# An attention step rebuilt ahead of a recurrent layer: projected block sums, transposed keys, wide rows made on TensorE

## The chip, the cores and the metric

The kernel runs on all 8 cores of one Trainium2 chip. Core 2b works on batch row b; the odd cores run the same program on zeros. The metric is the device time of the slowest core in microseconds (us).

## What is computed

For each batch row, x has T = 512 rows of D = 512 features. First an attention layer over 8 block sums, then a GRU over the 512 steps:

```
block_repr = x.reshape(8 blocks, 64, 512).sum(over the 64)
keys   = block_repr @ Wk.T ; keys = keys / sqrt(mean(keys^2) + eps) * rms_weight
scores = keys @ q ; attn = softmax(scores) ; attended = attn @ block_repr
y      = x + attended @ Wo.T           (the same row added to all 512 rows)
x1     = x + (y - mean) / sqrt(var + eps) * gamma + beta
out    = x1 + GRU(h0, x1)
```

(The reference takes its blocks from an input of 512 rows, so a block has 64 rows.)

## The kernel before

The engines' programs are written out by hand, each in its own order, and tied by semaphores. Everything in the attention step is float32.

**Loading.** SyncE's queue issues x tiles 0 and 2, then `wk_sb` and `wo_sb` (1 MB each, rows of 2 KB), then the four parts of `wih_sb` and of `whh_sb` (L267 to L273). ScalarE's queue issues x tiles 1 and 3, q and the rms weights broadcast to 8 partitions, h0 and the biases, and at the end beta and gamma, each broadcast to 128 partitions (L341 to L348).

**Attention.** TensorE warms up with `WARM[0]` = 26 products on a blank tile (`warm`, L681), then sums the blocks: for each x tile and each of the 4 feature chunks, the tile's 128x128 piece is the stationary operand and two selection columns stream (L690). VectorE copies the transposed sums to `brT` (L480). The keys are 4 products with `brT` stationary (8 columns) and `wk_sb` streaming in 512 columns (L697); they come out as 8 rows. ScalarE squares and sums them (L354), VectorE takes the product with q (L487), and after a root, a reciprocal and two small operations the 8 scores are widened and spread to 128 partitions by a product with the identity (L704). A softmax follows on VectorE and ScalarE (L499 to L507), then the weighted sum of the blocks (`wtd` L509, `att` L512, `att_b` L514), and last 4 products of `att_b` with `wo_sb` in 512 columns (L712). Each float32 product is two passes of TensorE, so the four of L712 show as 8 matmuls. Between the steps TensorE runs 4, 25, 18 and 40 warm-up products (`WARM[1]` to `WARM[4]`). GpSimd adds beta to x (`xb`, L288).

**Layer norm.** VectorE adds the projection to x (`summed`, L526), takes moments (L531, L534), normalizes (`normed`, L543 and L548); TensorE turns x1 (L721), ScalarE copies it out (L364).

**GRU.** Eight (segment, chunk) items per sweep and 12 sweeps; the first sweep multiplies x1T with `wih_sb` in float32 (L755), the others `whh16` with the states in float16 (L792). The first item needs x1T's first two tiles and all of `wih_sb`.

Of the kernel before, what the change touches and what calls it, by code (L numbers as in the profile page):

```python
# [20 lines left out]
P = 128  # L21
# [19 lines left out]
WARM = (26, 4, 25, 18, 40, 28)  # L41
# [6 lines left out]
def cond_resid_gru(nc, x, h0, q, rms_w, wkT, woT, ln_g, ln_b, w_ih, w_hh, b_ih, b_hh, out):  # L48
# [11 lines left out]
    with ExitStack() as ctx:  # L60
# [20 lines left out]
        q_b = sb("q_b", [SUM_BLOCKS, D])  # L81
        rw_b = sb("rw_b", [SUM_BLOCKS, D])
        wq_b = sb("wq_b", [SUM_BLOCKS, D])
# [7 lines left out]
        ones_row = sb("ones_row", [SUM_BLOCKS, P])  # L91
# [5 lines left out]
        junk = add[0:SUM_BLOCKS].rearrange("p (j s) t -> p j (s t)", j=2)  # L97
        brT = sb("brT", [P, C, SUM_BLOCKS])
        small = sb("small", [SUM_BLOCKS, 8])
        score_b = sb("score_b", [SUM_BLOCKS, P])  # L100
        soft = sb("soft", [P, 4, SUM_BLOCKS])
        softs = sb("softs", [P, 4])
        wtd = sb("wtd", [P, C, SUM_BLOCKS])
        att = sb("att", [P, C])
        att_b = sb("att_b", [P, C, P])
# [30 lines left out]
        def halves(t):  # L136
# [22 lines left out]
        (wk_in, wo_in, wih_in, whh_in, rows_in, norm_in, bias_in, id_zero, id_made, consts, q_made, br_done,  # L159
         br_ready, keys_done, key_sq, key_dot, key_rms, key_inv, score_made, score_wide, score_out, score_sb,  # L160
         top_made, low_made, exp_made, den_inv, attn_made, weighted, att_made, att_wide, proj_done, xb_ready, whh_diff_ready, steps_far, far_ready, far_within,
# [99 lines left out]
        with nc.Block() as block:  # L261

            @block.sync
            def _(sp):

                for n in range(0, N, 2):
                    sp.dma_start(x_sb[:, n, :], x[n * P:n * P + P, :]).then_inc(x_in[n], 16)  # L267
                sp.dma_start(wk_sb[:], wkT.rearrange("(c p) n -> p c n", p=P)).then_inc(wk_in, 16)
                sp.dma_start(wo_sb[:], woT.rearrange("(c p) n -> p c n", p=P)).then_inc(wo_in, 16)
# [9 lines left out]
            def _(pool):  # L279
# [5 lines left out]
                pool.wait_ge(norm_in, 32)  # L285
                for n in range(N):
                    pool.wait_ge(x_in[n], 16)
                    pool.tensor_tensor(xb[:, n, :], x_sb[:, n, :], beta_b[:], ALU.add).then_inc(xb_ready, 1)  # L288
# [50 lines left out]
            def _(act):  # L339
                for n in range(1, N, 2):  # L340
                    act.dma_start(x_sb[:, n, :], x[n * P:n * P + P, :]).then_inc(x_in[n], 16)  # L341
                act.dma_start(q_b[:], q.partition_broadcast(SUM_BLOCKS)).then_inc(rows_in, 16)
                act.dma_start(rw_b[:], rms_w.partition_broadcast(SUM_BLOCKS)).then_inc(rows_in, 16)
# [3 lines left out]
                act.dma_start(beta_b[:], ln_b.partition_broadcast(P)).then_inc(norm_in, 16)  # L347
                act.dma_start(gamma_b[:], ln_g.partition_broadcast(P)).then_inc(norm_in, 16)  # L348
# [117 lines left out]
            def _(dve):  # L466
# [7 lines left out]
                dve.memset(ones_row[:], 1.0).then_inc(consts, 1)  # L474
# [31 lines left out]
                dve.wait_ge(den_inv, 1)  # L506
                dve.tensor_scalar(soft[:, 3, :], soft[:, 2, :], softs[:, 2:3], None, ALU.mult).then_inc(attn_made, 1)  # L507
                dve.wait_ge(attn_made, 1)
                dve.tensor_tensor(wtd[:], brT[:], soft[:, 3:4, :].broadcast_to([P, C, SUM_BLOCKS]), ALU.mult  # L509
                                  ).then_inc(weighted, 1)  # L510
                dve.wait_ge(weighted, 1)
                dve.tensor_reduce(att[:], wtd[:], AXX, ALU.add).then_inc(att_made, 1)  # L512
                dve.wait_ge(att_made, 1)
# [161 lines left out]
            def _(pe):  # L675
# [48 lines left out]
                def products(i):  # L724
# [239 lines left out]
```

## Time and profile before

| | us |
|---|---|
| Median of 3 runs | 257.95 (255.68 to 258.32) |
| The profiled execution, slowest core | 255.7 |
| Its span, first to last instruction, slowest core (core 7) | 254.0 |
| Spans of the eight cores | 249.7 to 254.0 |
| PE, DVE, ACT, POOL busy in the span | 237.6, 190.8, 168.5, 118.6 |

The span begins with the first instruction of a core. Busy times overlap, and a busy TensorE is not one at its peak: the granted clock says whether it runs at 2.4 GHz (1.0) or 1.2 GHz (0.5). Shares of busy time are averages over stages with different limits. The 254.0 us fall into two parts here: the stage up to the first product of the GRU, and all that follows it.

### The profile page before, as it was taken

To read this page: it belongs to the slowest core of one execution; us is meant where nothing else is said; L and a number is where in the kernel's file an instruction comes from. 1 tells how busy PE (TensorE), PEld (TensorE's weight loads), DVE (VectorE), ACT (ScalarE), POOL (GpSimd) and SP (SyncE) were. 2 spreads that over 40 slices of the span, in tenths; PEclk is the share of its full clock that TensorE was granted. 3 is DMA by queue.
4 is the path that set the end of the run, shared out by engine and by line. 5 is a ranking of instruction groups with operands and counts; after the bars stand their busy time and mean duration, and the time that the engine had idled before them with its cause. 6 is when DMAs were issued, how large, how long until landed. Compare 5 with 4: busy or idle time off the path is not lost.

```text
span 254.0 us, 5367 instructions; the slowest of 8 cores (249.7 to 254.0 us)
## 1 busy us (share of the span) xinstructions
PE 237.6 (94%) x1809; PEld 196.8 (77%) x1809; DVE 190.8 (75%) x416; ACT 168.5 (66%) x500; POOL 118.6 (47%) x174
## 2 busy tenths in 40 slices
PE   7989697999999999999999889988999999999992
PEld 5816366888888888888888678876888888888771
DVE  0004378334776799999999988997888888888885
ACT  0205004445776887777777737787889888988982
POOL 1005200222223354444444415788777777777972
PEclk9659799999999999999999999999999999999999
DMA  6999970000000000000000000000000000000013
GB/s 135 277 221 332 319 280 16 3 0 0 1 3 0 0 3 0 5 1 3 0 0 3 1 3 1 3 0 0 4 1 3 0 4 0 4 0 0 3 44 124
DMA packets 4139, 11.39 MB, mean 45 GB/s; under 512 B 768, under 2 KB 768, under 8 KB 4112
## 3 DMA queue, kind: packets, MB, share of 16 engines
q1 hardware_dynamic: 3072, 9.96, 12.0%
q10 hardware_dynamic: 1040, 1.10, 2.6%
q8 instruction: 14, 0.23, 0.4%
q14 instruction: 13, 0.11, 0.1%
HBM read 10.01 MB, written 1.05 MB: 44 GB/s over the span
## 4 chain that ended last, share of the span: by engine, by line
PE 65%; DVE 11%; issue 4%; ACT 3%; POOL 1%; POOLq 0%; ACTq 0%; DVEq 0%
PE p_rn L792 24%; PE p_z L792 11%; PE p_rn L755 11%; PE p_z L755 5%; PE p_rn L783 3%; PE p_rn L781 3%; DVE p_rn L606 2%; DVE h L628 2%; PE p_rn L773 1%; PE p_z L773 1%; DVE p_rn L597 1%; PE p_rn L759 1%; PE p_rn L761 1%; DVE xb L651 1%; DVE wih_sb L593 1%
## 5 line engine op out<-in xcount | busy, mean ns | idle before, releaser
L309 POOL TENSOR_TENSOR add<-wo_sb,x_sb 128x256 f32<-128x256 f32 x96 | 69.8, 727 | 71.3 <-ACT x_sb L420 51.6
L792 PE MATMUL p_rn<-d,whh 128*128 128x256 f16 x320 | 56.0, 273 | 2.5 <-POOL d L319 2.5
L792 PE MATMUL p_rn<-h,whh 128*128 128x256 f16 x320 | 54.8, 273 | 0.0
L420 ACT ACTIVATE x_sb<-p_rn 128x256 f32<-128x256 f32 x96 | 36.7, 382 | 12.1 <-DVE p_rn L589 4.4
L792 PE MATMUL p_z<-h,whh 128*128 128x256 f16 x160 | 43.6, 272 | 0.0
L792 PE MATMUL p_z<-d,whh 128*128 128x256 f16 x160 | 43.6, 272 | 0.0
L390 ACT ACTIVATE wk_sb<-p_rn 128x256 f32<-128x256 f32 x80 | 30.7, 384 | 14.8 <-PE p_rn L792 14.3
L606 DVE TENSOR_TENSOR p_rn<-p_rn,gi 128x256 f32<-128x256 f32 x88 | 37.9, 431 | 2.6
L792 PEld LDWEIGHTS p_rn<-d,whh 128*128 128x128 f16 x320 | 29.6, 98 | 11.0 <-POOL d L319 7.7
L628 DVE TENSOR_TENSOR_SCAN h<-p_z,h,add 128x256 f16<-128x256 f32 x48 | 35.8, 746 | 0.1
L792 PEld LDWEIGHTS p_rn<-h,whh 128*128 128x128 f16 x320 | 31.0, 98 | 4.2 <-DVE h L628 0.3
L403 ACT ACTIVATE p_z<-p_z 128x256 f32<-128x256 f32 x80 | 32.0, 400 | 0.0
L402 ACT ACTIVATE wo_sb<-p_z 128x256 f32<-128x256 f32 x80 | 30.9, 386 | 0.0
L628 DVE TENSOR_TENSOR_SCAN h_cur<-p_z,h_cur,add 128x256 f32<-128x256 f32 x40 | 29.7, 741 | 0.8 <-POOL add L309 0.7
L755 PE MATMUL p_rn<-x1T,wih_sb 128*128 128x256 f32 x128 | 29.0, 380 | 0.7 <-ACT x1T L364 0.7
L319 POOL TENSOR_TENSOR d<-h_cur,h 128x256 f16<-128x256 f32 x40 | 26.9, 673 | 4.7 <-DVE h_cur L628 4.7
L755 PEld LDWEIGHTS p_rn<-x1T,wih_sb 128*128 128x128 f32 x128 | 24.2, 190 | 4.1 <-ACT x1T L364 0.9
L600 DVE TENSOR_TENSOR p_rn<-p_rn,wk_sb 128x256 f32<-128x256 f32 x40 | 17.2, 431 | 10.3 <-ACT wk_sb L390 10.2
L597 DVE SCALAR_TENSOR_TENSOR p_rn<-p_rn,bhh_sb,wk_sb 128x256 f32<-128x256 f32 x48 | 22.7, 472 | 0.6 <-ACT wk_sb L390 0.3
L293 POOL CAST gi_sb<-gi 128x512 f16<-128x512 f32 x8 | 4.9, 609 | 33.4 <-DVE gi L568 33.4
L681 PE MATMUL p_rn<-blank 128*128 128x256 f16 x141 | 18.8, 296 | 1.1 <-DVE blank L467 1.1
L783 PE MATMUL p_rn<-wih_sb,ident 128*128 128x256 f16 x80 | 19.6, 273 | 0.0
(134 smaller groups left out, 396.4 us busy)
## 6 DMA issues: line engine op xcount, KB each, us to landing
wih_sb<-w_ih SPq DMA_DIRECT2D x4, 768.0 KB, 20.5
whh_sb<-w_hh SPq DMA_DIRECT2D x4, 768.0 KB, 26.5
wk_sb<-wkT SPq DMA_DIRECT2D x1, 1024.0 KB, 11.9
wo_sb<-woT SPq DMA_DIRECT2D x1, 1024.0 KB, 19.8
out<-xb SPq DMA_DIRECT2D x4, 256.0 KB, 2.1
x_sb<-x ACTq DMA_DIRECT2D x2, 256.0 KB, 6.7
x_sb<-x SPq DMA_DIRECT2D x2, 256.0 KB, 6.5
beta_b<-ln_b ACTq DMA_DIRECT2D x1, 256.0 KB, 12.3
```

The source lines that it names most:

```text
L309: pool.tensor_tensor(add[:, i % SLOTS, :], zc[:, i % SLOTS, :], nt[:, i % SLOTS, :], ALU.mult).then_inc(add_ready, 1)
L319: pool.tensor_tensor(d16[(i // ITEMS + 1) % 2][:, chunk(i), cols], states_out(i)[:, chunk(i), cols], at_mid[:, chunk(i), cols], ALU.subtra ...
L390: act.activation(rs[:, i % SLOTS, :], products_r(i), ACT.Sigmoid).then_inc(r_ready, 1)
L402: act.activation(zc[:, i % SLOTS, :], pre, ACT.Sigmoid, scale=-1.0)
L403: act.activation(update(i), pre, ACT.Sigmoid).then_inc(z_ready, 1)
L420: act.activation(nt[:, i % SLOTS, :], products_n(i), ACT.Tanh).then_inc(n_ready, 1)
L597: dve.scalar_tensor_tensor(out=products_n(i), in0=products_n(i), scalar=b_n, in1=r, op0=ALU.add, op1=ALU.mult).then_inc(rhn_ready, 1)
L606: dve.tensor_tensor(products_n(i), products_n(i), gi[:, chunk(i), GATE_N, seg(i)], ALU.add).then_inc(npre_ready, 1)
L628: dve.tensor_tensor_scan(states[:, chunk(i), s.start + 1:s.stop + 1], update(i), add[:, i % SLOTS, :], states[:, chunk(i), s.start:s.start ...
L755: last = pe.matmul(places[g], wih_sb[:, h, columns(g)], x1T[:, h, s], start=(h == 0 and g != GATE_N), stop=(h == C - 1), skip_group_check= ...
L783: pe.matmul(places[g], ident16[:], base_low[:, c, KEPT[g], s], start=False, stop=False, skip_group_check=True)
L792: last = pe.matmul(places[g], whh16[:, h, columns(g)], states_of(i, h)[:, h, s], start=False, stop=(n == C - 1), skip_group_check=True)
```

## The change

On the loads: SyncE's queue takes all four x tiles; `wk_sb` and `wo_sb` hold feature 4p + c on partition p, so that a row of the transfer is 8 KB; the block sums pick their stationary columns with a step of 4 to match. q and the rms weights arrive as 4 rows of 128, beta and gamma as one row each, and no transfer is a broadcast.

TensorE turns q times rms weights into a column (`q_turned`) and makes the 128-partition beta and gamma with one product each of a row of ones. VectorE forms `xb` from the beta in PSUM. The keys come out transposed: 16 products with 128x128 pieces of `wk_sb` stationary and 8 columns streaming. Squares and products with q are then 128x32 tiles; 4 products with a 128x128 tile of ones sum both over the features and leave them on all partitions. `wo_sb` is applied to the 8 block sums (`values`, 4 products of 512 columns, 8 rows out), ahead of the softmax's use; the unnormalized exponentials are turned, copied and multiplied with `values` (one product over 8 partitions, 512 columns), and 1/denominator is applied in `summed`. The warm-up counts change.

```diff
-WARM = (26, 4, 25, 18, 40, 28)
+WARM = (14, 4, 4, 4, 30, 28)
 # sync
-for n in range(0, N, 2):
+for n in range(N):
     sp.dma_start(x_sb[:, n, :], x[n * P:n * P + P, :]).then_inc(x_in[n], 16)
-sp.dma_start(wk_sb[:], wkT.rearrange("(c p) n -> p c n", p=P)).then_inc(wk_in, 16)
+sp.dma_start(wk_sb[:], wkT.rearrange("(p c) n -> p c n", c=C)).then_inc(wk_in, 16)
 # gpsimd
-    pool.tensor_tensor(xb[:, n, :], x_sb[:, n, :], beta_b[:], ALU.add).then_inc(xb_ready, 1)
 # scalar
+act.wait_ge(gamma_wide, 1)
+act.copy(gamma_b[:], p_z[1][:]).then_inc(norm_in, 16)
+act.wait_ge(keys_out, 1)
+act.activation(parts[:, :, 0, :], keysT[:], ACT.Square).then_inc(key_sq, 1)
+act.wait_ge(key_sums, 1)
+act.activation(rms[:, 0, :], p_x[0][:, 64:64 + SUM_BLOCKS], ACT.Sqrt, bias=eps_col[:], scale=1.0 / D)
 act.wait_ge(low_made, 1)
 act.activation(soft[:, 2, :], soft[:, 1, :], ACT.Exp, accum_out=softs[:, 1:2]).then_inc(exp_made, 1)
+act.wait_ge(values_done, 1)
+act.copy(values[:], p_z[1][0:SUM_BLOCKS, :]).then_inc(values_out, 1)
 # vector
+dve.wait_ge(rows_in, 32)
+dve.tensor_tensor(wq_c[:], q_c[:], rw_c[:], ALU.mult).then_inc(q_made, 1)
 dve.wait_ge(br_done, 1)
 dve.tensor_copy(brT[:].rearrange("p c n -> p (c n)"), p_x[0][:, 0:C * SUM_BLOCKS]).then_inc(br_ready, 1)
+dve.wait_ge(q_turned, 1)
+dve.tensor_copy(wqT[:], p_z[4][:, 0:C]).then_inc(qT_made, 1)
+dve.wait_ge(beta_wide, 1)
+for n in range(N):
+    dve.wait_ge(x_in[n], 16)
+    dve.tensor_tensor(xb[:, n, :], p_z[0][:], x_sb[:, n, :], ALU.add).then_inc(xb_ready, 1)
...
-dve.tensor_tensor(wtd[:], brT[:], soft[:, 3:4, :].broadcast_to([P, C, SUM_BLOCKS]), ALU.mult)
-dve.tensor_reduce(att[:], wtd[:], AXX, ALU.add).then_inc(att_made, 1)
-dve.tensor_copy(att_b[:], att[:].unsqueeze(2).broadcast_to([P, C, P])).then_inc(att_wide, 1)
...
-    dve.tensor_tensor(y[:, n, :], x_sb[:, n, :], p_x[1][:], ALU.add).then_inc(y_ready, 1)
+    dve.scalar_tensor_tensor(out=y[:, n, :], in0=p_x[1][:], scalar=softs[:, 2:3], in1=x_sb[:, n, :],
+                             op0=ALU.mult, op1=ALU.add).then_inc(y_ready, 1)
 # tensor
-        last = pe.matmul(p_x[0][:, col:col + PER], x_sb[:, n, c * P:c * P + P], sel[:], start=True, stop=True)
+        last = pe.matmul(p_x[0][:, col:col + PER], x_sb[:, n, c:D:C], sel[:], start=True, stop=True)
 last.then_inc(br_done, 1)
+pe.wait_ge(norm_in, 32)
+pe.matmul(p_z[0][:], ones_sq[0:1, :], norm_rows[:, 0, :], start=True, stop=True).then_inc(beta_wide, 1)
+pe.transpose(p_z[4][:, 0:C], wq_c[:], ident[0:C, 0:C]).then_inc(q_turned, 1)
 warm(WARM[1])
 pe.wait_ge(br_ready, 1)
 pe.wait_ge(wk_in, 16)
-for c in range(C):
-    last = pe.matmul(p_x[1][0:SUM_BLOCKS, :], brT[:, c, :], wk_sb[:, c, :], start=(c == 0), stop=(c == C - 1))
+for d in range(C):
+    for c in range(C):
+        last = pe.matmul(p_x[1][:, d * SUM_BLOCKS:d * SUM_BLOCKS + SUM_BLOCKS],
+                         wk_sb[:, c, d * P:d * P + P], brT[:, c, :], start=(c == 0), stop=(c == C - 1))
 last.then_inc(keys_done, 1)
+pe.matmul(p_z[1][:], ones_sq[0:1, :], norm_rows[:, 1, :], start=True, stop=True).then_inc(gamma_wide, 1)
+pe.wait_ge(key_sq, 1)
+pe.wait_ge(key_dot, 1)
+for c in range(C):
+    last = pe.matmul(p_x[0][:, 64:64 + 2 * SUM_BLOCKS], ones_sq[:],
+                     parts[:, c].rearrange("p k n -> p (k n)"), start=(c == 0), stop=(c == C - 1))
+last.then_inc(key_sums, 1)
 warm(WARM[2])
-pe.matmul(p_x[0][:, 64:64 + SUM_BLOCKS], score_b[:], ident[0:SUM_BLOCKS, 0:SUM_BLOCKS], start=True, stop=True)
-warm(WARM[3])
+for c in range(C):
+    last = pe.matmul(p_z[1][0:SUM_BLOCKS, :], brT[:, c, :], wo_sb[:, c, :], start=(c == 0), stop=(c == C - 1))
+last.then_inc(values_done, 1)
+pe.wait_ge(exp_made, 1)
+pe.transpose(p_x[0][0:SUM_BLOCKS, 128:128 + P], soft[:, 2, :], ident[:]).then_inc(exp_turned, 1)
+warm(WARM[3])
+pe.wait_ge(values_out, 1)
+pe.wait_ge(exp_ready, 1)
-for c in range(C):
-    last = pe.matmul(p_x[1][:], att_b[:, c, :], wo_sb[:, c, :], start=(c == 0), stop=(c == C - 1))
-last.then_inc(proj_done, 1)
+pe.matmul(p_x[1][:], exp_rows[:], values[:], start=True, stop=True).then_inc(proj_done, 1)
 warm(WARM[4])
```

The first GRU items also wait for `xb_ready` and `values_out`, since they reuse the PSUM banks.

## Rows read from the trace of the kernel before

**Rows 1.** Cores: span, mean granted clock.

```profile
core 4: 249.7 us, clock 0.981
core 7: 254.0 us, clock 0.973
```

**Rows 2.** Windows of core 7: busy us (instructions) by engine, clock, DMA share, GB/s.

```profile
0.00:40.69 40.69, 33.56 (x171) 21.10 (x171) 14.56 (x46) 6.79 (x12) 5.75 (x10) 0.83 0.84 246
40.69:83.28 42.59, 42.59 (x202) 37.48 (x203) 24.98 (x48) 25.79 (x51) 9.37 (x14) 1.00 0.00 1
```

**Rows 3.** Timeline of core 7, attention and norm: start, duration, engine, line, operation.

```profile
6.74 5.36 PE L690 MATMUL p_z<-sel,x_sb 128*128 128x2 f32 x32 [0.72 <-DMA x_sb<-x]
11.96 1.01 PE L681 MATMUL p_rn<-blank 128*128 128x256 f16 x4
...
13.71 6.08 PE L697 MATMUL p_z<-wk_sb,brT 128*8 128x512 f32 x8 [0.74 <-DMA wk_sb<-wkT]
...
19.82 0.59 ACT L354 ACTIVATE add<-p_z 8x512 f32<-8x512 f32 x1 [10.99 <-PE p_z L697]
...
20.65 0.68 DVE L487 SCALAR_TENSOR_TENSOR add<-p_z,wq_b 8x512 f32<-8x512 f32 x1 [7.74 <-ACT add L354]
20.85 1.28 ACT L360 ACT_TABLE_LOAD   x1
...
23.37 0.95 DVE L503 TENSOR_SCALAR soft<-soft,softs 128x8 f32<-128x8 f32 x1
...
27.53 5.40 PE L712 MATMUL p_z<-wo_sb,att_b 128*128 128x512 f32 x8 [2.53 <-DVE att_b L514]
...
32.97 1.29 DVE L526 TENSOR_TENSOR y<-x_sb,p_z 128x512 f32<-128x512 f32 x2 [4.98 <-PE p_z L712]
...
40.06 0.58 ACT L364 COPY x1T<-p_z 128x512 f32<-128x512 f32 x1 [0.92 <-PE p_z L721]
40.69 3.72 PE L755 MATMUL p_rn<-x1T,wih_sb 128*128 128x256 f32 x16 [0.67 <-ACT x1T L364]
```

**Rows 4.** Windows of core 7, line 690 alone (block sums): PE, PEld, clock, DMA.

```profile
6.75:8.45 1.70, 1.70 (x16) 1.70 (x16) 1.00 1.03 371
9.00:11.60 2.60, 2.60 (x14) 2.60 (x14) 0.50 0.90 207
```

**Rows 5.** Windows of core 7, all engines, columns as in Rows 2.

```profile
14.00:16.00 2.00, 2.00 (x3) 0.27 (x2) 0.00 (x0) 0.00 (x0) 0.00 (x0) 0.50 0.96 115
...
18.00:20.00 2.00, 2.00 (x7) 0.41 (x6) 0.00 (x0) 0.18 (x1) 0.00 (x0) 0.82 0.95 330
...
30.00:32.00 2.00, 2.00 (x3) 0.73 (x3) 0.00 (x0) 0.00 (x0) 0.00 (x0) 0.50 1.02 326
```

**Rows 6.** Timelines of core 0, and the first GRU products of cores 1 and 6.

```profile
25.70 3.70 PE L712 MATMUL p_z<-wo_sb,att_b 128*128 128x512 f32 x8 [1.83 <-DVE att_b L514]
29.24 4.53 PE L681 MATMUL p_rn<-blank 128*128 128x256 f16 x40
...
37.16 5.41 PE L755 MATMUL p_rn<-x1T,wih_sb 128*128 128x256 f32 x16 [0.68 <-ACT x1T L364]
...
37.01 5.41 PE L755 MATMUL p_rn<-x1T,wih_sb 128*128 128x256 f32 x16 [0.68 <-ACT x1T L364]
...
37.53 5.41 PE L755 MATMUL p_rn<-x1T,wih_sb 128*128 128x256 f32 x16 [0.68 <-ACT x1T L364]
```

**Rows 7.** Window of core 0, columns as in Rows 2.

```profile
37.60:41.00 3.40, 3.40 (x10) 2.65 (x9) 2.84 (x7) 1.58 (x2) 0.00 (x0) 0.50 0.01 2
```

**Rows 8.** DMA issues of core 7: count, KB each, us from issue to landing.

```profile
wk_sb<-wkT SPq DMA_DIRECT2D x1, 1024.0 KB, 11.9
wo_sb<-woT SPq DMA_DIRECT2D x1, 1024.0 KB, 19.8
...
beta_b<-ln_b ACTq DMA_DIRECT2D x1, 256.0 KB, 12.3
...
h_sb<-h ACTq DMA_DIRECT2D x1, 2.0 KB, 8.1
```

More of the change, by code:

```diff
@@ L95, in cond_resid_gru @@
         add = sb("add", [P, SLOTS, L])
-        junk = add[0:SUM_BLOCKS].rearrange("p (j s) t -> p j (s t)", j=2)
         brT = sb("brT", [P, C, SUM_BLOCKS])
-        small = sb("small", [SUM_BLOCKS, 8])
-        score_b = sb("score_b", [SUM_BLOCKS, P])
+        keysT = sb("keysT", [P, C, SUM_BLOCKS])
+        parts = sb("parts", [P, C, 2, SUM_BLOCKS])
+        rms = sb("rms", [P, 2, SUM_BLOCKS])
         soft = sb("soft", [P, 4, SUM_BLOCKS])
         softs = sb("softs", [P, 4])
-        wtd = sb("wtd", [P, C, SUM_BLOCKS])
-        att = sb("att", [P, C])
-        att_b = sb("att_b", [P, C, P])
+        exp_rows = sb("exp_rows", [SUM_BLOCKS, P])
+        values = sb("values", [SUM_BLOCKS, D])
         y = sb("y", [P, N, D])
@@ L339, in _ @@
             def _(act):
[L340 to L343, printed above, removed]
+                act.dma_start(q_c[:], q.rearrange("(c p) -> c p", p=P)).then_inc(rows_in, 16)
+                act.dma_start(rw_c[:], rms_w.rearrange("(c p) -> c p", p=P)).then_inc(rows_in, 16)
+                act.dma_start(norm_rows[:, 0, :], ln_b.unsqueeze(0)).then_inc(norm_in, 16)
+                act.dma_start(norm_rows[:, 1, :], ln_g.unsqueeze(0)).then_inc(norm_in, 16)
                 act.dma_start(h0_sb[:], h0).then_inc(bias_in, 16)
@@ L689, in _ @@
                         col = c * SUM_BLOCKS + n * PER
-                        last = pe.matmul(p_x[0][:, col:col + PER], x_sb[:, n, c * P:c * P + P], sel[:],
-                                         start=True, stop=True)
+                        last = pe.matmul(p_x[0][:, col:col + PER], x_sb[:, n, c:D:C], sel[:], start=True, stop=True)
                 last.then_inc(br_done, 1)
+                pe.wait_ge(norm_in, 32)
+                pe.matmul(p_z[0][:], ones_sq[0:1, :], norm_rows[:, 0, :], start=True, stop=True).then_inc(beta_wide, 1)
+                pe.wait_ge(id_made, 1)
+                pe.wait_ge(q_made, 1)
+                pe.transpose(p_z[4][:, 0:C], wq_c[:], ident[0:C, 0:C]).then_inc(q_turned, 1)
                 warm(WARM[1])
@@ L695, in _ @@
                 pe.wait_ge(wk_in, 16)
[L696 to L698 removed]
+                for d in range(C):
+                    for c in range(C):
+                        last = pe.matmul(p_x[1][:, d * SUM_BLOCKS:d * SUM_BLOCKS + SUM_BLOCKS],
+                                         wk_sb[:, c, d * P:d * P + P], brT[:, c, :], start=(c == 0), stop=(c == C - 1))
                 last.then_inc(keys_done, 1)
[L700 to L709 removed]
+                pe.matmul(p_z[1][:], ones_sq[0:1, :], norm_rows[:, 1, :], start=True, stop=True).then_inc(gamma_wide, 1)
+                pe.wait_ge(key_sq, 1)
                 pe.wait_ge(key_dot, 1)
                 for c in range(C):
[L712 to L713 removed]
+                    last = pe.matmul(p_x[0][:, 64:64 + 2 * SUM_BLOCKS], ones_sq[:],
+                                     parts[:, c].rearrange("p k n -> p (k n)"), start=(c == 0), stop=(c == C - 1))
+                last.then_inc(key_sums, 1)
+                warm(WARM[2])
+                pe.wait_ge(wo_in, 16)
+                pe.wait_ge(norm_in, 48)
+                for c in range(C):
+                    last = pe.matmul(p_z[1][0:SUM_BLOCKS, :], brT[:, c, :], wo_sb[:, c, :], start=(c == 0),
+                                     stop=(c == C - 1))
+                last.then_inc(values_done, 1)
[5 more added lines that the diff above has]
+                pe.matmul(p_x[1][:], exp_rows[:], values[:], start=True, stop=True).then_inc(proj_done, 1)
                 warm(WARM[4])
@@ L736, in products @@
                         pe.wait_ge(x1T_ready, N)
+                    if i == 0:
+                        pe.wait_ge(xb_ready, N)
+                    if i == 1:
+                        pe.wait_ge(values_out, 1)
                     if i >= RN_BANKS:
```

93 lines of the change are left out of this document (34 added, 59 removed).

## The prediction, made before the changed kernel was timed

> **What bounds the kernel now.** I read the cores first, then the windows, then the timeline of the slowest core, then the clock. The cores end between 249.7 and 254.0 us, and the slowest is core 7 [rows 1]. Two windows cut its span where the GRU's first product starts, at 40.69 us [rows 2]. Behind that point TensorE is busy for all of 42.59 us of the first sweep, and the change touches nothing there. So the time is "start of the first GRU product" plus a remainder: 254.0 - 40.69 = 213.3 us. The profiled execution reads 255.7, that is 1.7 us outside the span. What the change is worth is how far it moves that 40.69, plus what it does to TensorE's clock at that point.
>
> Ahead of it the timeline [rows 3] shows one chain: block sums 6.74 to 12.1, keys 13.71 to 19.8 (they waited for `wk_sb`), squares, scores and softmax on ScalarE and VectorE until 27.5, the product with `wo_sb` 27.53 to 32.9, then 7.72 us of layer norm and turning (32.97 to 40.69). Half of this chain is TensorE at half speed. Line 690 shows what that means for passes that stream only 2 columns: 16 in 1.70 us at clock 1.00, 14 in 2.60 us at 0.50 with the ones at the edges counted in [rows 4]; over the whole row that is 0.11 us a pass at 2.4 GHz and about 0.215 at 1.2 GHz. The clock fell while only such passes ran. It came back after the keys had streamed 512 columns a pass for some 5 us: 0.50 in the window from 14 to 16 and 0.82 in 18 to 20 [rows 5]. A 512-column pass takes 0.43 us at 2.4 GHz (three whole ones and the rest of core 0's 3.70 us for 8 [rows 6]) and 0.855 at 1.2 (L712 of core 7 took 5.40 us for 8, half of them slow [rows 3]).
>
> **The change, step by step, for core 7.**
>
> Start. The four x tiles were on two queues and are on one. The same 1 MB is moved, the earliest tile sooner. Twelve warm-up products go, so TensorE is free at about 4 us, not 6.0; the sums follow the data. The last tile landed by 8 or so; its 8 passes cost 0.9 or 1.7 us. I put the end at 9.2 (8.8 to 10.2), against 12.1. The stationary columns are read with a step of 4; nothing in the trace shows what that costs. Lower bound nothing; upper bound a doubling of 32 passes, +3.5 us. I take nothing, as the load moves the same 128x128 values.
>
> Ahead of the keys TensorE now has two 512-column passes for beta (1.7 us at 1.2 GHz), the turn of q (0.2) and 4 warm-up products (0.9): 12.0 us. They wait for the two norm rows on ScalarE's queue, now third and fourth there. A transfer of 2 KB took 8.1 us from issue to landing, but behind two x tiles [rows 8]; issued at about 2.2 us these rows land between 4.5 and 10.3, and only the upper end matters. `wk_sb` landed at 1.66 + 11.9 = 13.6 [rows 8]. Until then the broadcasts of beta and gamma, 0.5 MB, shared the engines: 115 GB/s moved in 14 to 16 at a busy share of 0.96, 326 to 330 later [rows 5]. Without them, and with 8 KB rows, I expect it at 10 to 11.5, hidden. Keys start at 12.0, not 13.71: -1.7. `wo_sb`, landing before at 21.9 [rows 8], is wanted at about 24, hidden. VectorE's four `xb` additions (0.65 each, priced by L526 [rows 3]) lie beneath the keys; without that cover they would cost 2.6. GpSimd's part goes; the 0.95 us of L503, a 128x8 operation, falls away with it [rows 3].
>
> Keys. 16 products are 32 passes with a 128x128 load each and 8 columns. The nearest row is line 690. At 1.2 GHz 32 x 0.215 = 6.9 us, at 2.4 GHz 3.6; the old keys took 6.08. I take 6.9, because narrow passes run directly ahead of and during the keys, and in core 7 the clock fell and stayed low in just such a stretch [rows 4, 5]. End at 19.0, against 19.8.
> The Trainium skill (TensorE: Matmul & The Clock Gate, section LDWEIGHTS) prices a load by its columns alone, 128/1.2 = 107 ns. That is line 690's pass at clock 1.00, and by it the keys would be 3.4 us and the whole 255, an estimate; the window at 0.50 shows nearly twice that a pass.
>
> Behind the keys. Gamma's product: 2 passes, 1.7 us. ScalarE stands waiting for it, so its copy (0.58, as L364 [rows 3]) is ahead of the squares, and the sums are behind both: copy, square (0.25) and three handovers are 1.1 us. The sums by ones: 8 passes, 1.75. Together 4.6, to 23.6.
> Then TensorE has 4 warm-up products (0.85) and `values`, 8 passes of 512 columns: 6.84 us at 1.2 GHz. Together 7.7 if the clock never rises, 3.9 at full clock. As at the old keys it should rise part of the way through (the old ones took 6.08 of a possible 6.84 [rows 3]); with the warm-up ahead of it I take 6.3 (5.6 to 7.3), to 29.9. The softmax runs beneath: root 0.3, table load 1.28 [rows 3], exponential 0.4, done at 25.7. So the four removed VectorE steps (about 2.5 us) really leave the path, but the `wo_sb` product, which used to be 3.7 to 5.4 us at the end, is not off it: TensorE cannot begin it before 23.6 and it ends last. Then ScalarE's copy (0.58 with handovers 0.8) and one product in two passes, 0.86: first sum at 31.7, not 32.97. `summed` with a scalar costs 0 to 0.1 more each, priced by L487 (0.68 against 0.65), three on the path: +0.2. Total: -1.1 us.
>
> The clock at the first GRU products. In core 0 the warm-up ended at 33.8 and only turns followed; the clock fell to 0.50 from 37.6 to 41.0 [rows 7], and 16 passes took 5.41 us where core 7 took 3.72: 1.7 us lost [rows 3, 6]. Cores 1 and 6 show the same row, the other five don't [rows 6]. With 30 instead of 40 products the warm-up ends 1.1 us sooner after the projection, so the empty time before the first product grows from 3.4 to 4.6 us. I expect the drop in nearly all cores, at 1.7 to 3.4 us; I take 2.5. Net for core 7: +1.4.
>
> Other cores. Core 0's first sum came at 29.4, with L712 at full clock throughout [rows 6]; the new chain has more of its time in narrow passes and puts them all at 30 to 32. The slowest will have 32.0 + 0.2 + 7.7 + 2.9 = 42.8; + 213.3 + 1.7 = 257.8 us, against 255.7 for the profiled execution: +2.1. Two of the three runs shown lie 2.3 to 2.6 above that execution, I think because a late core also met the drop. As the new sum charges the drop already, I add a third of that: **258.5 us**. Against the median this is +0.2%.
>
> **Rivals.**
> The late drop lasts twice as long (slower): 0.50 from before the first product for some 7 us. For it: core 7's first low stretch, at 0.50 in the windows at 9 and at 14 and ending within 18 to 20, was much longer than core 0's 3.4 us [rows 4, 5, 7]. Against: the products that follow are wide and unbroken. Price 3.4 to 5.1 in place of 2.5: 261. It decides if the clock falls while TensorE waits for x1, before the first product. Chance 0.20.
> Rows or strided loads late (slower): norm rows at 10.3, or half of the 3.5 us of the strided loads, put the keys at 13.2 to 14: 260.5. Against: the queue ahead of the rows is empty now. 0.10.
> Narrow passes at 0.11 us, the clock at 1.00 when the keys start (faster): keys 3.6, gamma 0.9, sums 0.9, values 3.9: -3.3 - 0.8 - 0.9 - 2.4 = -7.4, some given back as cores with late data lose less: 252. Against: line 690 in core 7, where 26 warm-up products ahead did not hold it, and now 14. 0.12.
> No late drop (no change or a little faster): 258.5 - 2.5 = 256. For it: five of eight cores had none. Against: the empty time grows. 0.13.
> The forecast itself has 0.40 and its own range is 256.5 to 260.5; 0.05 is for what I don't see.
>
> **Range and chances.** From the faster rival's upper part to the slower one's: 253.5 to 262. A measurement of this kernel can tell about 1% (2.6 us) from no change. Faster: 0.12 and half of the no-drop case, 0.18. Slower: 0.30 and the upper edge of the forecast, 0.36. Within 1%: 0.46.
>
> **What would show it.** Right: TensorE's keys row with 32 matmuls near 6.9 us at 0.50; `values` ending after the exponential, with ScalarE's copy as the last release before the projection; 0.50 in the windows around the first GRU products in most cores; no VectorE operation of 128x8 above 0.3 us. Wrong: a clock of 1.00 at the keys (then the time is near 252), the keys waiting for `wk_sb` or the norm rows, block sums slower than 0.22 us a pass, or a first GRU product before 37 us.

## The result, and the profile after

The changed kernel takes 260.89 us (median of 4 runs, 260.78 to 261.71) against 256.98 us (4 runs, 255.68 to 258.32): ratio 1.0159, 95% interval 1.0091 to 1.0227. It is slower by about 3.9 us (2.3 to 5.8 by the interval). The program has a second, slower state: ratios and intervals leave executions in it out, medians are over all runs. The profiled execution took 260.78 us. Its cores, by span and mean granted clock:

```profile
core 0: 259.0 us, clock 0.936
...
core 6: 257.2 us, clock 0.987
core 7: 258.7 us, clock 0.937
```

All eight cores now lie within 1.8 us, where they were 4.3 us apart [rows 1]. Core 0, now the slowest by 0.3 us, waited 0.5 and 0.3 us for x tiles and ended its block sums at 12.6. I follow core 7, as before. Its timeline, answering to [rows 3]:

```profile
1.06 3.14 PE L676 MATMUL p_rn<-blank 128*128 128x256 f16 x14 [1.06 <-DVE blank L466]
4.02 7.44 PE L685 MATMUL p_z<-sel,x_sb 128*128 128x2 f32 x32
11.39 2.07 PE L688 MATMUL p_z<-norm_rows,ones_sq 1*128 1x512 f32 x2
...
13.62 2.48 DVE L487 TENSOR_TENSOR xb<-p_z,x_sb 128x512 f32<-128x512 f32 x4
14.23 6.83 PE L697 MATMUL p_z<-brT,wk_sb 128*128 128x8 f32 x32
20.99 2.07 PE L700 MATMUL p_z<-norm_rows,ones_sq 1*128 1x512 f32 x2
...
23.16 0.58 ACT L350 COPY gamma_b<-p_z 128x512 f32<-128x512 f32 x1 [17.95 <-PE p_z L700]
23.64 0.23 ACT L352 ACTIVATE parts<-keysT 128x32 f32<-128x32 f32 x1
23.92 1.89 PE L705 MATMUL p_z<-parts,ones_sq 128*128 128x16 f32 x8 [0.86 <-ACT parts L352]
...
26.60 5.95 PE L713 MATMUL p_z<-wo_sb,brT 128*8 128x512 f32 x8
...
33.20 0.29 PEld L721 LDWEIGHTS p_z<-values,exp_rows 8*128 8x128 f32 x2 [0.30 <-ACT values L359]
...
34.37 1.41 DVE L520 SCALAR_TENSOR_TENSOR y<-p_z,softs,x_sb 128x512 f32<-128x512 f32 x2 [0.80 <-PE p_z L721]
...
42.32 6.71 PE L767 MATMUL p_rn<-x1T,wih_sb 128*128 128x256 f32 x16 [0.72 <-issue]
```

Read it as two losses. The first sum `y` starts at 34.37 where it was 32.97, and the first GRU product at 42.32 where it was 40.69: 1.6 us later. Its 16 passes then take 6.71 us instead of 3.72: 3.0 us. Together 4.6 of the 4.7 us by which core 7's span grew. Nothing behind them changed: 258.7 - 42.32 = 216.4, that is 213.3 and the 3.0.

Windows of core 7, columns as in [rows 2]; the last is the first GRU product:

```profile
0.00:42.30 42.30, 37.08 (x152) 25.50 (x153) 13.52 (x46) 7.37 (x13) 0.70 (x6) 0.71 0.71 224
14.30:21.00 6.70, 6.70 (x34) 6.67 (x33) 1.80 (x4) 0.00 (x0) 0.00 (x0) 0.50 1.03 335
27.00:31.00 4.00, 4.00 (x6) 0.69 (x5) 0.18 (x2) 0.72 (x3) 0.00 (x0) 0.50 1.02 349
32.00:39.00 7.00, 5.68 (x39) 3.54 (x37) 5.33 (x18) 2.15 (x3) 0.00 (x0) 1.00 0.13 54
42.30:48.90 6.60, 6.58 (x17) 5.31 (x18) 3.66 (x8) 1.58 (x2) 0.00 (x0) 0.54 0.00 1
```

Keys and the product with `wo_sb` run wholly or mostly at 0.50 (1.2 GHz), the tail of the attention at 1.00, and then the clock drops once more, in core 7 from 41.6 to 48.4 us, under nearly all of the first GRU product. Seven of the eight cores have this second drop for about 6.8 us, core 3 for 3.4. In all eight it begins ahead of that product, by 0.6 to 2.5 us. In core 7 DMA is no longer a limit: its rate in 14.3 to 21 is 335 GB/s where it was 115 at 14 to 16 [rows 5], and `wk_sb` and `wo_sb` land at about 12.9 and 16.1, ahead of their use:

```profile
wk_sb<-wkT SPq DMA_DIRECT2D x1, 1024.0 KB, 10.3
wo_sb<-woT SPq DMA_DIRECT2D x1, 1024.0 KB, 13.0
```

### The profile page after: what moved, and what is told of

It reads as the page before. It is cut to its first block, busy times and chain, and to the rows that moved or that the text cites. A ratio compares the mean times of both kernels' runs of the same rounds, so it can differ in the third digit from the quotient of the medians.

```text
span 258.7 us, 5328 instructions; the slowest of 8 cores (257.2 to 259.0 us)
## 1 busy us (share of the span) xinstructions
PE 244.2 (94%) x1790; PEld 203.1 (78%) x1790; DVE 189.9 (73%) x416; ACT 169.2 (65%) x501; POOL 113.5 (44%) x170
## 4 chain that ended last, share of the span: by engine, by line
PE 64%; DVE 11%; issue 4%; ACT 3%; POOL 1%; POOLq 0%; ACTq 0%; DVEq 0%
PE p_rn L804 24%; PE p_rn L767 11%; PE p_z L804 11%; PE p_z L767 5%; PE p_rn L793 3%; PE p_rn L795 3%; DVE p_rn L601 2%; DVE h L623 2%; PE p_z L785 1%; PE p_rn L785 1%; DVE p_rn L592 1%; DVE wih_sb L588 1%; DVE xb L646 1%; PE p_rn L771 1%; DVE y L570 1%
## 5 line engine op out<-in xcount | busy, mean ns | idle before, releaser
L767 PE MATMUL p_rn<-x1T,wih_sb 128*128 128x256 f32 x128 | 30.4, 393 | 0.7 <-issue 0.7
L767 PEld LDWEIGHTS p_rn<-x1T,wih_sb 128*128 128x128 f32 x128 | 25.2, 198 | 4.5 <-issue 0.9
L795 PE MATMUL p_rn<-wih_sb,ident 128*128 128x256 f16 x80 | 19.6, 273 | 0.0
L793 PE MATMUL p_rn<-wih_sb,ident 128*128 128x256 f16 x80 | 19.6, 273 | 0.0
## 6 DMA issues: line engine op xcount, KB each, us to landing
wo_sb<-woT SPq DMA_DIRECT2D x1, 1024.0 KB, 14.2
```

The costliest lines, as they stand in the source:

```text
L767: last = pe.matmul(places[g], wih_sb[:, h, columns(g)], x1T[:, h, s], start=(h == 0 and g != GATE_N), stop=(h == C - 1), skip_group_check= ...
L793: pe.matmul(places[g], ident16[:], base_high[:, c, KEPT[g], s], start=(g != GATE_N), stop=False, skip_group_check=True)
L795: pe.matmul(places[g], ident16[:], base_low[:, c, KEPT[g], s], start=False, stop=False, skip_group_check=True)
```

## Experiments

Four questions: what made the block sums end at 11.4 us; what the late drop costs; what gamma's product costs where it stands; and which part of the change is good. Ratios are to the kernel before; "below the changed kernel" is a difference of medians.

**1. More warm-up ahead of the block sums.**

```diff
-WARM = (14, 4, 4, 4, 30, 28)
+WARM = (26, 4, 4, 4, 30, 28)
```

> The changed kernel with the first warm-up count back at 26 (was 14); nothing else. Theory A (TensorE is at 1.2 GHz from its first instruction although the clock row reads 1.00 until its first event, and 14 products are too few to lift it): the block sums run at about 0.11 us a pass for most of their 32 passes, start near 5.5 and end near 9.5 to 10.5 instead of 11.4, the first sum of x and projection comes 1 to 2 us earlier, time 1 to 2 us below the changed kernel. Theory B (the 0.23 us a pass of the block sums is the price of the stationary columns read with a step of 4): the passes stay at 0.23, the sums end at 13, and the time is 1 to 1.5 us above the changed kernel.

263.06 us, ratio 1.0242 (1.0199 to 1.0285): slower still, by 2.2 us against the changed kernel. The clock did rise: in core 5, 17 of the warm-up products took 3.40 us and the next 11 took 1.00 (the one at each edge counted). But the block sums took 7.52 us all the same, now starting at 5.5 instead of 4.0. That the sums were slow for want of warm-up fell; a pass costs 0.235 us at either clock. This can be seen only against run 5.

**2. Ten more warm-up products after the projection.**

```diff
-WARM = (14, 4, 4, 4, 30, 28)
+WARM = (14, 4, 4, 4, 40, 28)
```

> The changed kernel with the warm-up count behind the projection back at 40 (was 30). Theory (the shorter warm-up lets the clock fall while TensorE waits for x1, before the first GRU product): the fall comes later or not at all, the first 16 passes of the GRU take 3.7 to 5.4 us in each core instead of 5.1 to 6.7, time 1 to 2 us below the changed kernel. Rival (the fall comes from the narrow turns, not from the count): no change within 0.5 us.

260.61 us (258.04 to 261.11), 1.0143 (1.01 to 1.0185), 0.3 us below the changed kernel. Its profiled execution is the fastest of the five, 258.04, and there the second drop is absent in all cores (the 16 passes take 3.69 us). The other four read 260.4 to 261.1, some 2.4 more. In each of them one core ends at 258.7 to 259.4 us with a mean clock of 0.937, and the other seven at 254.8 to 257.4. That this one core still had the drop, and set the time, is inferred from these figures.

**3. Rows of 2 KB and neighbouring columns again.**

```diff
-sp.dma_start(wk_sb[:], wkT.rearrange("(p c) n -> p c n", c=C))
+sp.dma_start(wk_sb[:], wkT.rearrange("(c p) n -> p c n", p=P))
...
-last = pe.matmul(..., x_sb[:, n, c:D:C], sel[:], ...)
+last = pe.matmul(..., x_sb[:, n, c * P:c * P + P], sel[:], ...)
```

> The changed kernel with the old feature layout: 2 KB rows for both attention weights and stationary columns next to each other in the block sums. Theory A (the step costs little, the slow clock costs much): passes of the block sums at 0.21 instead of 0.23 us, that is 0.5 us in all; the weights land a little later, hidden; time within 0.8 us of the changed kernel. Theory B (the step doubles the load): passes at 0.11 us, sums ending at 8 to 9, time 3 us lower.

260.57 us, 1.0146 (1.0103 to 1.0189). The same line in two cores of this kernel:

```profile
4.02 6.83 PE L685 MATMUL p_z<-sel,x_sb 128*128 128x2 f32 x32
```

```profile
4.02 2.07 PE L685 MATMUL p_z<-sel,x_sb 128*128 128x2 f32 x16
```

The first is core 5: 0.213 us a pass, which is the 1.2 GHz price. The second is core 1: the first 16 passes at 0.13. So 14 warm-up products lifted the clock in some cores and not in others: three of the eight (0, 4, 5) ran all their sums at the slow rate. In such a core the step of 4 costs only 32 x (0.235 - 0.213) = 0.7 us. The time hardly moved, as it is that of the slowest core: the spans run from 255.3 to 258.5 us. Theory A's time held, its pass of 0.21 us in those three cores only.

**4. The kernel before with the changed kernel's warm-up counts.**

```diff
-WARM = (26, 4, 25, 18, 40, 28)
+WARM = (14, 4, 4, 4, 30, 28)
```

> The kernel before with only the warm-up counts of the change (14, 4, 4, 4, 30, 28). Theory (the counts are a large part of the loss): block sums at 1.2 GHz throughout, the clock low at the projection and low at the first GRU products; time 1.5 to 4 us above the kernel before, so that the counts alone explain half or more of the difference of 3.9 us. Rival (the loss is in the rebuilt attention, the counts matter little): within 1 us of the kernel before.

258.8 us, 1.0074 (1.004 to 1.0107): the counts alone cost some 2 us (1.0 to 2.7 by the interval), half of the loss. Block sums took 6.96 us in seven of eight cores, against 5.36 in [rows 3], and the `wo_sb` product 5.3 to 6.3.

**5. Runs 1 and 3 together.**

```diff
-WARM = (14, 4, 4, 4, 30, 28)
+WARM = (26, 4, 4, 4, 30, 28)
...
-last = pe.matmul(..., x_sb[:, n, c:D:C], sel[:], ...)
+last = pe.matmul(..., x_sb[:, n, c * P:c * P + P], sel[:], ...)
```

> The changed kernel with 26 warm-up products at the start and the old feature layout (2 KB rows, block sums that read neighbouring columns). Set against e1_start26, which has the first edit alone. Theory (a pass whose 128x128 stationary piece is read with a step of 4 takes 0.235 us whatever the clock, and one with neighbouring columns 0.11 us at 2.4 GHz): the block sums take 3.7 to 5.5 us instead of 7.5 and end near 10 instead of 13; time 2 to 3 us below e1_start26's 263.1, at 260 to 261. Rival (the passes were slow in e1_start26 for another reason, such as the data's arrival): sums still 7.5 us, time unchanged.

260.07 us, 1.0122 (1.0061 to 1.0183): 3.0 below run 1, from which only the step and the row length set it apart. Line 685 in core 5, run 1 and then run 5:

```profile
5.53 7.52 PE L685 MATMUL p_z<-sel,x_sb 128*128 128x2 f32 x32
```

```profile
5.68 4.58 PE L685 MATMUL p_z<-sel,x_sb 128*128 128x2 f32 x32
```

And windows of that line alone, run 1 and then run 5 (PE, PEld, clock, DMA):

```profile
5.60:7.00 1.40, 1.40 (x7) 1.40 (x7) 1.00 0.83 229
8.00:13.00 5.00, 5.00 (x22) 4.96 (x22) 0.50 0.97 326
```

```profile
5.80:7.20 1.40, 1.40 (x15) 1.40 (x14) 1.00 0.81 242
8.00:10.00 2.00, 2.00 (x12) 2.00 (x11) 0.53 1.01 261
```

At 1.00, 15 passes with neighbouring columns (those at the edges counted) fit into 1.40 us where 7 strided ones do; at 0.50 the strided ones keep their rate. So a strided pass has a price of its own, 0.235 us, that doesn't follow the clock. What it costs does: 3.0 us here, where the clock of run 5 stayed up to 8.1 us, that is for some 22 of the 32 passes, and 0.7 where it is down throughout.

The Trainium skill (TensorE: Matmul & The Clock Gate, section LDWEIGHTS) gives 128/1.2 = 107 ns for such a load. The 15 passes at clock 1.00 agree with it; the strided passes take more than twice as much, at both clocks.

**6. Gamma's product and copy behind the projection.**

```diff
-pe.matmul(p_z[1][:], ones_sq[0:1, :], norm_rows[:, 1, :], ...).then_inc(gamma_wide, 1)
 pe.wait_ge(key_sq, 1)
...
 pe.matmul(p_x[1][:], exp_rows[:], values[:], start=True, stop=True).then_inc(proj_done, 1)
+pe.matmul(p_z[4][:], ones_sq[0:1, :], norm_rows[:, 1, :], ...).then_inc(gamma_wide, 1)
```

> The changed kernel with gamma's product and ScalarE's copy of it moved from between keys and squares to behind the projection. Theory (TensorE and ScalarE work in one chain there, so both the two passes and the copy are on the path): the sums by ones start 2.3 us earlier, the first sum of x and projection too, time 1.5 to 2.5 us below the changed kernel's 260.9. Rival (the rise of the clock during the values product then comes later in that product and gives it back): first sum only 0.5 to 1 us earlier.

258.45 us, 1.0057 (1.0029 to 1.0085), 2.4 below the changed kernel. Core 3:

```profile
21.66 1.86 PE L704 MATMUL p_z<-parts,ones_sq 128*128 128x16 f32 x8 [0.60 <-ACT parts L350]
...
31.90 1.02 PE L720 MATMUL p_z<-norm_rows,ones_sq 1*128 1x512 f32 x2
...
33.01 0.59 ACT L359 COPY gamma_b<-p_z 128x512 f32<-128x512 f32 x1 [2.13 <-PE p_z L720]
```

The sums by ones start 2.3 us earlier (21.66 against 23.92), and gamma itself lies hidden beneath the first layer-norm steps, at half the price as the clock is up there. Cores 1 and 7 also lost the late drop; the slowest, core 0, kept it (6.69 us for its 16 passes).

**7. TensorE kept busy between the turns.**

```diff
-WARM = (14, 4, 4, 4, 30, 28)
+WARM = (14, 4, 4, 4, 44, 28)
...
     turn_x1(n)
+    warm(6)
```

> The changed kernel with 44 warm-up products behind the projection and 6 more behind each of the first two turns of x1, so that TensorE is hardly idle up to the first GRU product. Theory (the loss at the first GRU products is a clock that falls in the idle time): 16 passes take 3.7 us in every core, granted clock 1.00 at 38 to 50 us; time 2 to 3 us below the changed kernel, 258 to 259. Rival (the fall has another cause): 5 to 6.7 us for the 16 passes as before.

258.19 us, 1.004 (1.0016 to 1.0064), 2.7 below the changed kernel. Core 7, timeline and a window:

```profile
42.09 3.69 PE L767 MATMUL p_rn<-x1T,wih_sb 128*128 128x256 f32 x16
```

```profile
42.00:46.00 4.00, 3.93 (x19) 3.50 (x19) 3.45 (x8) 1.58 (x2) 0.00 (x0) 1.00 0.01 2
```

The product starts as late as in the changed kernel (42.09), yet its passes take 3.69 us, here and in every other core. The late drop is worth 2.7 us, and it goes when TensorE's idle time ahead of that product is filled.

**8. The kernel before with its clock held.** One warm-up product between two block sums, more ahead of the keys, ahead of the `wo_sb` product and at the end, and the fills of run 7; loads, rows and attention stay as before.

```diff
-WARM = (26, 4, 25, 18, 40, 28)
+WARM = (26, 8, 25, 28, 44, 28)
...
+if n < N - 1 or c < C - 1:
+    warm(1)
...
     turn_x1(n)
+    warm(6)
```

> The kernel before with more warm-up products, in its attention as it was: one between each two block sums, counts 26, 8, 25, 28, 44, and 6 behind each of the first two turns. Theory (its spread of first GRU products, 36.2 to 40.7 us, and its late drop are the clock's): keys at 2.4 GHz take 3.5 to 4.5 us instead of 5 to 6.4, the projection 3.7 us in all cores, 16 GRU passes 3.7 us in all cores; time 2 to 4 us below the kernel before, 253 to 255. Rival (waiting for the attention weights takes up what the keys gain): 256.

254.61 us (10 runs, 251.86 to 258.85; 253.9 over the seven in the ratio), 0.9873 (0.9827 to 0.9919). The keys took 3.59 us in every core (6.08 in [rows 3]), the `wo_sb` product 3.60 to 3.70. The cores are now 8 us apart, 245.3 to 253.4. Core 4, the fastest:

```profile
10.68 3.59 PE L699 MATMUL p_z<-wk_sb,brT 128*8 128x512 f32 x8 [0.55 <-DMA wk_sb<-wkT]
...
17.86 0.23 DVE L503 TENSOR_SCALAR soft<-soft,softs 128x8 f32<-128x8 f32 x1
...
18.92 0.19 DVE L509 TENSOR_TENSOR wtd<-brT,soft 128x32 f32<-128x32 f32 x1
```

Core 3, the slowest:

```profile
14.51 3.59 PE L699 MATMUL p_z<-wk_sb,brT 128*8 128x512 f32 x8 [2.89 <-DMA wk_sb<-wkT]
...
21.58 4.95 POOL L288 TENSOR_TENSOR xb<-x_sb,beta_b 128x512 f32<-128x512 f32 x4 [20.11 <-DMA gamma_b<-ln_g]
21.69 1.18 DVE L503 TENSOR_SCALAR soft<-soft,softs 128x8 f32<-128x8 f32 x1
...
24.15 1.21 DVE L509 TENSOR_TENSOR wtd<-brT,soft 128x32 f32<-128x32 f32 x1
```

With the clock held, what sets the end is the loads: core 3 waited 2.89 us for `wk_sb`, and its tiny VectorE steps took 1.2 us instead of 0.2 because GpSimd's additions ran at the same time.
The Trainium skill (SBUF — State Buffer, section Who interferes with whom) says that a VectorE instruction with two SBUF inputs contends with a GpSimd instruction that reads SBUF; L509 here (0.19 against 1.21 us) agrees.

**9. Run 8 with the change's loads, beta and gamma as rows.** Both row products stand behind the block sums; `xb` moves to VectorE.

```diff
-WARM = (26, 8, 25, 28, 44, 28)
+WARM = (26, 6, 25, 28, 44, 28)
...
 last.then_inc(br_done, 1)
+pe.wait_ge(norm_in, 32)
+pe.matmul(p_z[0][:], ones_row[0:1, :], norm_rows[:, 0, :], ...).then_inc(beta_wide, 1)
+pe.matmul(p_z[1][:], ones_row[0:1, :], norm_rows[:, 1, :], ...).then_inc(gamma_wide, 1)
```

> The kernel before with the warm-up products of e8_before_held, and with the change's loads: x on one queue, beta and gamma as one row each, both widened by products behind the block sums, xb on VectorE. The attention is the old one, with its 2 KB rows. Theory (in e8_before_held the slowest core waited for wk_sb until 14.5 us and its VectorE steps of the softmax were held up by GpSimd's xb): the score steps take at most 0.3 us each, keys start at 11 to 13 us in all cores, time 1 to 3 us below e8_before_held's 254.6. Rival (the two products and their copies on the way cost what the broadcasts cost): 254 to 255.

254.79 us, 0.99 (0.9856 to 0.9943). Windows of core 3: block sums, then the two halves of the keys.

```profile
6.00:9.50 3.50, 3.50 (x45) 3.50 (x45) 0.00 (x0) 0.00 (x0) 0.00 (x0) 1.00 0.81 241
13.90:17.00 3.10, 3.10 (x4) 0.49 (x5) 0.00 (x0) 0.00 (x0) 0.00 (x0) 0.50 1.01 370
17.00:19.90 2.90, 2.90 (x6) 0.38 (x4) 0.00 (x0) 0.00 (x0) 0.00 (x0) 0.67 1.03 336
```

The clock held through the sums and fell behind the row products; the keys took 4.9 to 6.1 us. The gain of even loads was given back there, so the sum of both didn't come, and the rival's 254 to 255 held.

**10. The rebuilt attention with its clock held.** Plain rows (run 3), gamma late (run 6), fills between the turns (run 7), and one warm-up product after each two passes of the sums and of the keys.

```diff
-WARM = (14, 4, 4, 4, 30, 28)
+WARM = (26, 4, 4, 4, 36, 28)
...
     last = pe.matmul(..., wk_sb[:, c, d * P:d * P + P], brT[:, c, :], ...)
+    if d < C - 1 or c < C - 1:
+        warm(1)
```

> The changed kernel with the rebuilt attention kept and the clock held: old feature layout (2 KB rows, neighbouring columns), 26 warm-up products first, one between each two block sums and between each two key products, 6 in the wait for the squares, gamma's product behind the projection, 36 behind it and 6 behind each of the first two turns. Theory (the rebuilt chain is shorter than the old one and lost only by running at 1.2 GHz): keys 5.3 us instead of 6.8, sums by ones 0.9, values 3.5, first sum of x and projection at 25 to 26 us, time 249 to 252. Rival (the narrow passes pull the clock down in spite of the products between them): 6.8 us or more for the keys and 256 to 258.

256.03 us, 0.9952 (0.9919 to 0.9986): 4.9 below the changed kernel, 1.2 below before. Windows of core 4, block sums and then keys, each with its fills:

```profile
7.00:10.50 3.50, 3.50 (x44) 3.50 (x43) 0.00 (x0) 0.00 (x0) 0.00 (x0) 1.00 1.01 282
14.60:21.80 7.20, 7.19 (x47) 7.20 (x48) 0.00 (x0) 0.00 (x0) 0.00 (x0) 0.50 1.02 350
```

The fills held the clock through the sums. It fell between 10.8 and 13.9 us, in seven of eight cores ahead of the first key pass (behind the beta row and a wait for `wk_sb`), and the keys with their fills didn't bring it back: it stayed at 0.50 to 24 or 28 us. The expected 249 to 252 us missed; the rival, a clock pulled down in spite of the fills and 256 to 258 us, held.

**11. The kernel before with the change's loads alone.** x on one queue, beta and gamma as rows with both their products behind the block sums, `xb` on VectorE; 2 KB rows, q and the rms weights still broadcast, old attention, old counts.

```diff
-for n in range(0, N, 2):
+for n in range(N):
     sp.dma_start(x_sb[:, n, :], x[n * P:n * P + P, :]).then_inc(x_in[n], 16)
...
-act.dma_start(beta_b[:], ln_b.partition_broadcast(P)).then_inc(norm_in, 16)
+act.dma_start(norm_rows[:, 0, :], ln_b.unsqueeze(0)).then_inc(norm_in, 16)
```

> The kernel before with only the change's loads (x on one queue, beta and gamma as rows widened by products behind the block sums, xb on VectorE), 2 KB rows for the attention weights, the old attention and the old warm-up counts. Theory (the loads are not what made the change slower; the narrow chain at 1.2 GHz and the counts are): within 1 us of the kernel before, the four wide passes ahead of the keys (up to 3.4 us) set against the waits for wk_sb and the held-up VectorE steps that they replace. Rival (the wide passes and the later x are a third of the loss): 1.5 us or more above it.

254.1 us (253.8 to 254.47), 0.9875 (0.9837 to 0.9913): this part of the change is a gain of 3.1 us (2.2 to 4.2 by the interval). Both expectations missed. Spans are 251.4 to 252.4. Core 0:

```profile
15.38 5.01 PE L701 MATMUL p_z<-wk_sb,brT 128*8 128x512 f32 x8
...
23.98 0.23 DVE L504 TENSOR_SCALAR soft<-soft,softs 128x8 f32<-128x8 f32 x1
...
25.97 3.70 PE L716 MATMUL p_z<-wo_sb,att_b 128*128 128x512 f32 x8 [0.35 <-DVE att_b L515]
...
37.48 3.69 PE L763 MATMUL p_rn<-x1T,wih_sb 128*128 128x256 f32 x16 [0.72 <-issue]
```

The keys start later than in [rows 3] (two row products stand ahead of them), but the softmax is free of GpSimd, the `wo_sb` product takes 3.70 us in every core instead of 5.40 in core 7, and no core has the late drop.

**12. Beta's product ahead of the block sums, gamma's behind the projection,** in run 9.

```diff
-WARM = (26, 6, 25, 28, 44, 28)
+WARM = (24, 18, 25, 28, 36, 28)
...
+pe.wait_ge(norm_in, 32)
+pe.matmul(p_z[0][:], ones_row[0:1, :], norm_rows[:, 0, :], ...).then_inc(beta_wide, 1)
 for n in range(N):
```

> The kernel before (old attention, 2 KB rows) with the change's loads and rows, the warm-up products of e8_before_held, and the two row products where they cost least: beta's ahead of the block sums, gamma's behind the projection. Counts 24, 18, 25, 28, 36. Theory (in e9_before_held_rows the clock fell from about 11 to 17 us, through the two row products and most of the keys; with 18 wide warm-up products in their place, as in e8_before_held, it holds): keys 3.6 us, first sum of x and projection at 25 to 27.5 us in all cores, granted clock 1.00 from the block sums to the GRU; time 1.5 to 3 us below e11_before_loads's 254.1, at 251 to 252.5. Rival (the keys only wait longer for wk_sb, which landed at 12.5 to 13.5): 253.5 to 254.5.

254.98 us (10 runs), 0.9928 (0.9904 to 0.9952). It missed. Windows of core 0, block sums with their fills:

```profile
7.00:10.00 3.00, 3.00 (x22) 2.68 (x22) 0.00 (x0) 0.00 (x0) 0.00 (x0) 0.68 1.06 327
10.00:14.00 4.00, 4.00 (x29) 4.00 (x28) 0.00 (x0) 0.00 (x0) 0.00 (x0) 0.50 1.03 259
```

The clock fell at 7 to 10 us, behind the row product, so part or all of the sums and most of the 18 warm-up products ran at half rate and the keys started at 16.5 to 18.4. Three cores (0, 2, 5) had also waited 0.6 to 1.5 us for the product's rows. But cores 3, 4 and 6 hadn't, and there TensorE was busy without a gap up to the fall. Core 3, whose clock fell at 9.4:

```profile
4.00:9.30 5.30, 5.30 (x38) 3.71 (x36) 0.00 (x0) 1.25 (x2) 0.00 (x0) 1.00 0.93 257
```

So no wait is needed for the fall. That the row product brings it about is argued from what ran last, not shown.

**What the 3.9 us are made of.** Loads and rows: -3.1 (run 11). Counts: +2.1 (run 4). The rest, by difference and if the parts add: +4.9 for the rebuilt attention with its strided loads and gamma on the path. They need not add: holding the clock gained 2.5 (run 8) and the loads 3.1, but the two together 2.4 (run 9). Inside the changed kernel, taking out gamma's place gives 2.4 (run 6) and the late drop 2.7 (run 7). Run 10 against run 9, with the same loads and much the same measures for the clock, puts the rebuilt attention 1.2 us above the old one, with intervals that overlap. The 8 KB rows were not run without the step, so their own worth is open. The fastest kernels measured, 254.1 and 254.6 (ratios 0.9875 and 0.9873), both keep the old attention; the first differs from before by the loads alone.

## Why the prediction was right and wrong

The time, 260.89, lies within 253.5 to 262, but 2.4 above the forecast, and slower where "within 1%" had the largest chance. Its +0.2% was against the three runs known then (257.95 us); with the fourth run the median is 256.98, so part of the 1.6% is the base. The miss in the chain was larger: for core 7 the steps give 31.7 + 7.9 + 2.5 + 213.3 = 255.4 us, and its span was 258.7. The sum then adds 0.3 for a later core, charges the drop at 2.9 where its own step says 2.5, and adds 0.7 once more; these narrowed the miss by luck. That the slower rival's 261 us came out is luck too: it rests on the late drop alone, while 2.2 us of the miss came from the block sums. Step by step, for core 7:

- **Block sums end at 9.2 (8.8 to 10.2): wrong, 11.4.** This is the step that failed. "The sums follow the data", with 8 passes at 0.9 or 1.7 us behind the last tile, and the step of 4: "I take nothing, as the load moves the same 128x128 values". TensorE, not the data, was the limit: 32 passes of 0.235 us, 7.5 us from 4.0 on. Two causes, each enough by itself. In five cores (1, 2, 4, 5, 6) 14 warm-up products had not lifted the clock; run 3 has three such cores, with 6.83 to 6.96 us for the sums without the step. In cores 0, 3 and 7 it was up, in core 7 until 7.5 us, and the step alone kept a pass at 0.235 there, as in run 1. I had the upper bound, +3.5 us, and it is near what the step cost with the clock mostly up (3.0, run 5 against run 1); the reason for taking nothing was no row. The rival of late rows or strided loads (0.10, 260.5) came nearest: it had half of that price and the keys at 13.2 to 14. Its sign, a pass above 0.22 us, was met, but it knew nothing of a slow clock in the sums.
- **Keys start at 12.0: 14.2,** by those same 2.2 us. The 2.8 us from sums to keys held. `wk_sb` landed at 12.9, not 10 to 11.5, still hidden; the norm rows were on time.
- **Keys 6.9: 6.83.** Right, and right to set line 690's pass at 0.50 above its pass at 1.00.
- **Behind the keys 4.6: 4.7** (20.99 to 25.65): gamma's product 2.07 with its tail, copy 0.58, sums by ones 1.89 for 1.75. Run 6 shows that these were on the path.
- **Warm-up and `values` 6.3 (5.6 to 7.3): 6.9.** Within its range. The product did end last: ScalarE's copy released the projection, as forecast.
- **First sum at 31.7: 34.4,** 2.2 from the block sums and 0.5 from this product.
- **From first sum to first GRU product 7.9: 7.95.** No 128x8 operation of VectorE was above 0.28 us, and `xb` took 2.48 beneath the keys.
- **Late drop 2.5, in nearly all cores: right in kind, mis-sized.** All eight cores had it. It lasted 6.8 us in seven and began ahead of the product, while TensorE waited for x1, as the slower rival had it, and cost core 7 3.0 us, within the forecast's 1.7 to 3.4. That rival's price of 3.4 to 5.1 was too high, as part of the drop lies over idle time before the product. Run 7 shows the mechanism.
- **The faster rival (clock 1.00 at the keys)** is refuted, but not by its own sign. Five cores read 1.00 at the keys and took the same 6.83 to 6.97 us for them. Core 1, keys and then the start of `values`, all engines:

```profile
14.50:21.00 6.50, 6.50 (x32) 6.47 (x32) 1.61 (x3) 0.00 (x0) 0.00 (x0) 1.00 1.03 326
26.60:31.50 4.90, 4.90 (x9) 0.83 (x8) 0.55 (x3) 1.13 (x3) 0.00 (x0) 1.00 1.00 340
```

The number of passes in a stretch tells the rate; the recorded clock didn't.

On the loads the prediction gave 1.7 us at the keys and 0.95 on VectorE. Alone this part is worth 3.1 us (run 11), and by another way: the keys start later there than before, while the softmax is free of GpSimd and neither the `wo_sb` product nor the first GRU product runs at half rate. Whether the changed kernel has this gain in full, with TensorE's slow passes laid over it, is argued by difference and not shown.

## What to carry to other kernels

Warm-up products that look idle may be what pays for the products behind them: before removing any, see at which rate those run and what the clock does in the next gap. A product turned round so that it streams 8 columns 32 times instead of 512 columns 8 times wasn't cheaper at 1.2 GHz (6.83 us against 6.08, part of which ran at full clock), and here it didn't raise the clock. When a change has parts, price the one that frees a queue or a port apart from the one that reshapes the products: here the first was worth 3.1 us and the whole lost 3.9.

## What the runs showed of the hardware

- The clock's record reads 1.00 until its first event, although TensorE begins at 1.2 GHz. In core 5 of the changed kernel 14 warm-up products fill 1.06 to 4.02 us, 0.21 each, at a recorded 1.00; in run 1 the rate doubled within the warm-up (17 in 3.40 us, then 11 in 1.00, those at the edges counted) with 1.00 in both windows:

```profile
1.10:4.50 3.40, 3.40 (x17) 2.41 (x18) 0.73 (x7) 0.79 (x1) 0.29 (x1) 1.00 0.67 240
4.50:5.50 1.00, 1.00 (x11) 0.90 (x10) 0.00 (x0) 0.69 (x2) 0.00 (x0) 1.00 1.29 78
```

- A pass whose fp32 128x128 stationary piece is read with a step of 4 columns took 0.235 us at either clock; with neighbouring columns it took 0.11 at 2.4 GHz and 0.213 at 1.2. Why is open.
- With one warm-up product between every two block sums, of two passes each, the clock stayed at 1.00 through the sums in runs 8 to 10. In run 12 the same products ran there behind a row product, and it fell. Between the key products of run 10 they didn't bring a fallen clock back, and in core 3 the clock fell while they ran.
- Ahead of each fall in runs 9, 10 and 12 stood products with a one-partition operand; in run 8, without them, the clock held through sums and keys in all eight cores. The idle waits beside them are not needed for the fall (run 12, cores 3, 4 and 6). Whether the one-partition operand is the reason stays open, as run 8 also differs in its loads from runs 9 and 12.
